# Flamingo gated layer on one core: row statistics of the FFN move to ScalarE, with reordered opening, weight loads and last tile

### What is the reference?

```python
x = x + tanh(g_xattn) * mixer(ctx, ctx, layernorm(x), ssm_kernel, D)      # causal long convolution of k*v per head, times q
# mixer: kv = einsum('bhil,bhjl->bijhl'); y = irfft(rfft(kv) * rfft(kernel)); out = einsum(y + kv*D, q)
x = x + tanh(g_ffn) * ffn(layernorm(x))

def ffn(inputs):                                   # [8, 512, 1024]
    x = residual = bf16(inputs)
    h = mx_layernorm(x, ln_w, ln_b)                # a second mean and variance of each row
    h = bf16(mx_quant(h) @ mx_quant(W1).T + b1)    # W1: 4096 x 1024; mx_quant: one exponent for 32 values, 8 bits
    h = mx_gelu(h)
    h = bf16(mx_quant(h) @ mx_quant(W2).T + b2)    # W2: 1024 x 4096
    return bf16(residual + h)
```

### What does the change do?

- FFN: the two statistics of each row tile go from VectorE (`bn_stats`, `bn_aggr`) to ScalarE (a sum of x, a sum of squares with `accum_out`, a scaling), at new places of its list; the one ScalarE normalisation between them moves with them.
- The order of the first layer 1 banks is another; VectorE quantises weight tile 6 right after its clip, and takes the first hidden peaks later.
- Opening: the gate is loaded first, the taps' high half is scaled and rounded in one operation, the first slab is loaded in two steps with a semaphore each, the first kk_hi cast runs ahead of the row statistics.
- Mixer jobs: the next raw weights are loaded right behind the store that frees their slot; ScalarE's clip runs ahead of its kk_hi rounding.
- Last tile: layer 2 makes first the left, then the right 512 columns, and each half is summed and stored by itself.

```diff
@@ mixer, sync
+            sp.dma_start(gate[:], ...).then_inc(gate_loaded, 16)
             sp.dma_start(taps[:, P:PADK], taps_in).then_inc(const_loaded, 16)
...
-            sp.wait_ge(taps_stored, 32)
-            load_slab(0)
+            sp.wait_ge(taps_stored[0], 16)
+            load_half(0, 0)
+            sp.wait_ge(taps_stored[1], 16)
+            load_half(0, 1)
             load_slab(1)
...
-                if h - 2 in quant_of and quant_of[h - 2] + 3 < JOBS - 1:
-                    load_job(quant_of[h - 2] + 3)
...
                     store_job(quant_of[h - 1])
+                    if quant_of[h - 1] + 3 < JOBS - 1:
+                        load_job(quant_of[h - 1] + 3)
@@ mixer, tensor (first stretch of head 0: all products of the slab's high half, then those of its low half)
+                if h == 0 and i == 0:
+                    order = [(d, c) for d, c in order if c < 2] + [(d, c) for d, c in order if c == 2]
@@ mixer, scalar
             squares(0)
+            high_half(0)
             ln_stats(0)
-            high_half(0)
...
                     squares(h + 1)
+                    if h in quant_of:
+                        job_clip(quant_of[h])
                     high_half(h + 1)
@@ mixer, vector
-            nc.vector.tensor_scalar(taps, taps, gate_tanh[:], None, ALU.mult).then_inc(taps_scaled, 1)
-            dve.wait_ge(taps_scaled, 1)
-            nc.vector.tensor_copy(taps_hi, taps).then_inc(taps_hi_ready, 1)
+            nc.vector.tensor_scalar(taps_hi, taps, gate_tanh[:], None, ALU.mult).then_inc(taps_hi_ready, 1)
@@ ffn
-    for b in range(FILL, banks + LAG):
-        first_banks += [(0, b)] if b < banks else []
-        first_banks += [(1, b - LAG)] if b >= FILL + LAG else []
+    first_banks = [(g, b) for g in range(2) for b in range(FILL, KEPT)]
+    for b in range(KEPT, banks):
+        first_banks += [(0, b)]
+        first_banks += [(1, (b + KEPT) // 2)] if (b - KEPT) % 2 == 0 else []
+    first_banks += [(1, b) for b in range(banks) if b >= FILL and (1, b) not in first_banks]
@@ ffn, tensor, layer2
+                if t == tiles - 1:
+                    c = part
+                    for k in range(HID // P):
+                        mm = nc.tensor.matmul(acc_ps[s][:, c * 512:(c + 1) * 512], hidden[g % 2][:, k, s * P:(s + 1) * P],
+                                              w2_rows(k)[:, c * 512:(c + 1) * 512], start=(k == 0), stop=(k == HID // P - 1))
+                    mm.then_inc(l2_ready, 1)
+                    return
@@ ffn, scalar (second_statistics has the same three operations, on n_bf)
+            def first_statistics(t):
+                i, u = t % GROUP, t - EARLY
+                x = xin[t % X_LOADS]
+                act.wait_ge(x1_loaded[u % X_LOADS], 16 * (u // X_LOADS + 1))
+                if u >= GROUP:
+                    act.wait_ge(hw_ready, u - GROUP + 1)
+                    act.wait_ge(rstd1, u - GROUP + 1)
+                nc.scalar.activation(n_bf[i][:], x, ACT.Identity, scale=-1.0 / L, accum_out=neg_mean1[i][:]).then_inc(mean1, 1)
+                ...
+                nc.scalar.activation(n_bf[i][:], x, ACT.Square, bias=neg_mean1[i][:], accum_out=spread1[:]).then_inc(sum1, 1)
+                ...
+                nc.scalar.activation(var_eps1[i][:], spread1[:], ACT.Copy, scale=1.0 / L, bias=EPS).then_inc(var1, 1)
...
-                        if g == 2 and b == 11:
-                            for s in range(GROUP):
-                                first_norm(GROUP * (g + 1) + s)
+                        if g == 2 and b == 3:
+                            first_statistics(GROUP * (g + 1))
+                        if g == 2 and b == 5:
+                            first_norm(GROUP * (g + 1))
+                        if g == 2 and b == 6:
+                            second_statistics(GROUP * (g + 1))
                     gelu(g, 3)
...
-                for s in range(GROUP):
-                    if g != 1 and g + 2 < groups:
-                        first_norm(GROUP * (g + 2) + s)
+                if g >= 2 and g + 2 < groups:
+                    for step in (first_statistics, first_norm, second_statistics):
+                        for s in range(GROUP):
+                            step(GROUP * (g + 2) + s)
@@ ffn, vector
             for j in range(KEPT, W_TILES):
                 weight_ints(j)
-                if j > KEPT:
+                if j > KEPT + 1:
                     weight_quant(j - 1)
                 weight_scales(j)
                 weight_clip(j)
-                if j in (KEPT, 11):
-                    peak(0, 0 if j == KEPT else 1)
+                if j == KEPT:
+                    weight_quant(j)
+                if j in (8, 12):
+                    peak(0, j // 4 - 2)
...
-                for s in range(GROUP):
-                    if 1 <= g and g + 1 < groups:
-                        second_statistics(GROUP * (g + 1) + s)
...
-                for s in range(GROUP):
-                    if g + 2 < groups:
-                        first_statistics(GROUP * (g + 2) + s)
```

More of the change, by code:

```diff
@@ L40 @@
 EARLY = 2 * GROUP
-LAG = 6
 W_TILES = 16
@@ L183, in mixer_block @@
         fill_ps += [y_ps[:, 512 * i:512 * i + 512].rearrange("p (a r) -> p a r", a=2) for i in (3, 4)]
-        const_loaded, taps_stored = sem("const_loaded"), sem("taps_stored")
+        const_loaded, taps_stored, gate_loaded = sem("const_loaded"), [sem("taps_hi_stored"), sem("taps_lo_stored")], sem("gate_loaded")
         ident_zero, ident_ready, half_ready = sem("ident_zero"), sem("ident_ready"), sem("half_ready")
-        pads_zeroed, taps_skip, gate_ready, taps_scaled = sem("pads_zeroed"), sem("taps_skip"), sem("gate_ready"), sem("taps_scaled")
+        pads_zeroed, taps_skip, gate_ready = sem("pads_zeroed"), sem("taps_skip"), sem("gate_ready")
         taps_hi_ready, taps_lo_ready = sem("taps_hi_ready"), sem("taps_lo_ready")
         slab_loaded = [sem("slab_loaded0"), sem("slab_loaded1")]
+        first_hi_loaded = sem("first_hi_loaded")
         k_loaded = [sem("k_loaded0"), sem("k_loaded1")]
@@ L230, in load_k, with load_half @@
                 sp.dma_start(k_ext[h % 2][:].rearrange("p n c -> p (n c)"), ctx_e[h]).then_inc(k_loaded[h % 2], 16)
+            def load_half(h, half):
+                src = bass.AP(tensor=scratch.tensor, offset=(h + half * HEADS) * PADK + 1, ap=[[1, P], [1, L]])
+                done = first_hi_loaded if h == 0 and half == 0 else slab_loaded[h % 2]
+                sp.dma_start(slab[h % 2][:, half, :].bitcast(F32), src).then_inc(done, 16)
             def load_slab(h):
                 for half in range(2):
-                    src = bass.AP(tensor=scratch.tensor, offset=(h + half * HEADS) * PADK + 1, ap=[[1, P], [1, L]])
-                    sp.dma_start(slab[h % 2][:, half, :].bitcast(F32), src).then_inc(slab_loaded[h % 2], 16)
+                    load_half(h, half)
             def load_w(n):
@@ L284, in _ @@
             sp.wait_ge(taps_hi_ready, 1)
-            sp.dma_start(scratch[0:HEADS, :], taps_hi.bitcast(F32)).then_inc(taps_stored, 16)
+            sp.dma_start(scratch[0:HEADS, :], taps_hi.bitcast(F32)).then_inc(taps_stored[0], 16)
             sp.wait_ge(taps_lo_ready, 1)
-            sp.dma_start(scratch[HEADS:2 * HEADS, :], taps_lo[:].bitcast(F32)).then_inc(taps_stored, 16)
-            sp.wait_ge(taps_stored, 32)
-            load_slab(0)
+            sp.dma_start(scratch[HEADS:2 * HEADS, :], taps_lo[:].bitcast(F32)).then_inc(taps_stored[1], 16)
+            sp.wait_ge(taps_stored[0], 16)
+            load_half(0, 0)
+            sp.wait_ge(taps_stored[1], 16)
+            load_half(0, 1)
             load_slab(1)
@@ L361, in conv_stretch @@
                 if i == 0:
-                    pe.wait_ge(slab_loaded[s], 32 * (h // 2) + 32)
                     pe.wait_ge(lo_ready, h + 1)
+                    if h == 0:
+                        pe.wait_ge(first_hi_loaded, 16)
+                    elif s == 0:
+                        pe.wait_ge(slab_loaded[s], 32 * (h // 2) + 16)
+                    else:
+                        pe.wait_ge(slab_loaded[s], 32 * (h // 2) + 32)
                     if h >= 1:
@@ L368, in conv_stretch @@
                 deepest = (end - 1) // PAIR
-                for d in range(deepest + 1):
-                    begin = max(first, d * PAIR)
[L371 to L374, removed]
+                terms_of = ((0, kk_hi), (0, kk_lo), (1, kk_hi))
+                order = [(d, c) for d in range(deepest + 1) for c in range(3)]
+                if h == 0 and i == 0:
+                    order = [(d, c) for d, c in order if c < 2] + [(d, c) for d, c in order if c == 2]
+                for n, (d, c) in enumerate(order):
+                    half, kk_part = terms_of[c]
+                    begin = max(first, d * PAIR)
+                    if h == 0 and i == 0 and (d, c) == (0, 2):
+                        pe.wait_ge(slab_loaded[0], 16)
```

(136 more changed lines are left out.)

28 lines of the change are left out of this document (1 added, 27 removed).

### What did one profiled run look like?

One profiled execution on the slowest core, in us unless ns is written; L12 is line 12 of the kernel. 1 busy time (PEld: TensorE's weight loads), 2 busy tenths in 40 slices (PEclk: granted clock), 3 DMA queues, 4 the chain that ended last, 5 costly groups with the idle time before them and its releaser, 6 DMA issues. The chain is left out here.

```text
span 1930.3 us, 28627 instructions
## 1 busy us (share of the span) xinstructions
PE 1854.4 (96%) x11432; PEld 1476.1 (76%) x11432; DVE 1625.8 (84%) x1866; ACT 1042.8 (54%) x1311; POOL 880.8 (46%) x645
## 2 busy tenths in 40 slices
PE   6999999999999989999987897999999999999998
PEld 5999889999998879998975566666667776666773
DVE  5888898989999979998859998988988888889843
ACT  5666656555668677776734345444454543444440
POOL 2888888788899889998940000000000000000000
PEclk9999999999999999999998998999999999999999
DMA  7665657777757587785758312112212212121112
GB/s 241 213 221 175 192 180 229 228 260 267 220 188 234 188 254 209 242 256 188 212 202 328 88 55 77 66 51 70 77 45 77 77 68 69 51 77 56 44 44 77
DMA packets 165477, 294.24 MB, mean 152 GB/s; under 512 B 106144, under 2 KB 106144, under 8 KB 157152
## 3 DMA queue, kind: packets, MB, share of 16 engines
q1 hardware_dynamic: 165344, 292.41, 46.9%
HBM read 222.05 MB, written 45.68 MB: 139 GB/s over the span
## 5 line engine op out<-in xcount | busy, mean ns | idle before, releaser
L372 PE MATMUL y_ps<-kk_hi,slab 128*128 128x352 f32 (+6 forms) x3328 | 882.9, 348 | 33.6 <-DMA slab<-taps_scratch 18.4
L372 PEld LDWEIGHTS y_ps<-kk_hi,slab 128*128 128x128 f32 x3328 | 598.3, 190 | 89.7 <-issue 26.2
L372 PE MATMUL y_ps<-kk_lo,slab 128*128 128x352 f32 (+6 forms) x1664 | 576.4, 346 | 0.0
L1073 PE MATMUL l_ps<-f_xq_T,w_rest 128*128 128x256 bf16 x3136 | 348.4, 273 | 7.8 <-DMA f_xq_T<-f_hq 6.3
L1073 PEld LDWEIGHTS l_ps<-f_xq_T,w_rest 128*128 128x128 bf16 x3136 | 307.3, 98 | 47.5 <-issue 6.7
L1136 ACT ACTIVATE arena<-l_ps,b_c 128x256 bf16<-128x256 f32 x496 | 207.2, 473 | 247.4 <-PE l_ps L1073 242.4
L854 POOL TENSOR_TENSOR terms<-terms 128x768 f32<-128x768 f32 x127 | 332.1, 2615 | 10.0
L372 PEld LDWEIGHTS y_ps<-kk_lo,slab 128*128 128x128 f32 x1664 | 315.5, 190 | 27.2
L1374 POOL TENSOR_TENSOR f_rstd<-f_var_eps,f_neg_half 128x1 f32<-128x1 f32 x28 | 15.3, 548 | 673.0 <-DVE f_var_eps L1194 673.0
L1091 PE MATMUL acc_ps<-raw_room,arena 128*128 128x512 bf16 x1024 | 226.2, 379 | 0.0
L1091 PE MATMUL acc_ps<-w_T,arena 128*128 128x512 bf16 x1024 | 226.2, 379 | 0.0
(11 more groups left out here) (147 smaller groups left out, 2298.3 us busy)
## 6 DMA issues: line engine op xcount, KB each, us to landing
slab<-taps_scratch SPq DMA_DIRECT2D x128, 512.0 KB, 4.9
arena<-in_w_m SPq DMA_DIRECT2D x32, 1024.0 KB, 7.0
arena<-x_scratch SPq DMA_DIRECT2D x60, 512.0 KB, 3.8
raw_room<-in_ctx_e SPq DMA_DIRECT2D x64, 384.0 KB, 3.4
arena<-in_w SPq DMA_DIRECT2D x22, 1024.0 KB, 6.9
x_tile<-in_x_t SPq DMA_DIRECT2D x32, 512.0 KB, 5.0
out_t<-arena SPq DMA_DIRECT2D x32, 512.0 KB, 2.6
w_scratch<-arena SPq DMA_DIRECT2D x22, 512.0 KB, 7.4
```

Source lines behind the costliest of these rows:

```text
L372: mm = nc.tensor.matmul(y_ps[:, at + begin - first:at + end - first], slab[s][:, half, d * P:(d + 1) * P], kk_part[s][:, begin - d * PAIR: ...
L1073: mm = nc.tensor.matmul(l1_ps[bank % L1_BANKS][:, a, :], w1_tile(b)[:, k, a * P:(a + 1) * P], inputs[:, k, :], start=(k == 0), stop=(k == ...
```

### What were the times without the change?

| What | Before |
|---|---|
| time, median of 3 runs (lowest to highest) | 1933.82 us (1930.59 to 1935.32) |
| the profiled execution: its own time, and its span | 1932.06 us, 1930.3 us |
| busy: PE, DVE, ACT, POOL | 1854.4 (96%), 1625.8 (84%), 1042.8 (54%), 880.8 us (46%) |
| window 30 to 1150 us (mixer and FFN opening), PE busy of 1120 us | 1079.93 us |
| window 1150 to 1210 us, PE busy of 60 us; granted clock | 48.89 us; 0.91 |
| windows 1210 to 1270 and 1270 to 1330 us, PE busy of 60 us each | 60.00 us |
| the same, DVE and ACT busy | 54.80 and 52.41; 25.16 and 25.04 us |
| 32 matmuls of layer 1 just after the wait at 1167 us, and in the next group | 5.72 and 3.66 us |
| 64 matmuls of layer 1 at 1103 us, and at 1229 us | 8.48 and 7.15 us |
| last matmul ends, last VectorE operation ends, span ends | 1923.92, 1927.22, 1930.3 us |
| ScalarE's three operations of row statistics on 128x1024, in the mixer | 1.06 + 0.19, 1.15 + 0.19, 0.20 us |
| start of the first kk_hi cast, start of the first x statistics | 11.18, 8.63 us |

### Did it help?

The edit saved 1.6% of the run time.

| | Before | After |
|---|---|---|
| time, median | 1932.46 us (1930.59 to 1935.32) | 1902.74 us (1901.54 to 1902.94) |
| ratio | | 0.9844, 95% interval 0.9827 to 0.9861 |
| span of the profiled execution | 1930.3 us | 1900.9 us |
| busy PE, DVE, ACT, POOL | 1854.4, 1625.8, 1042.8, 880.8 us | 1848.5, 1535.4, 1179.2, 1007.0 us |

What follows compares the result with a forecast made beforehand. The prediction took TensorE (96% busy) to bound the kernel; its terms, 3 + 7 + 7.6 + 13.1 + 1.6 + 0.7 = 33 us, gave 1901 us, range 1893 to 1913.

Steps and rivals of the forecast that it cites:

- later groups: FFN groups after group 3: gapless; ScalarE's new work, about 11 us per group, falls where it idles, so nothing gained or lost.
- Group 3: FFN group 3: the 11.1 us of waits for bias adds go, plus 2 of slow matmuls, 13.1 us in all.
- The jobs' loads: Mixer jobs: their new order moves slack that TensorE hardly waits for, 0 to 1 us, 0.7 in the sum.
- these 9 us: Mixer: TensorE's 9 us of waits for VectorE, outside the sum; the time would be lower if they also went.
- First banks: FFN's first layer 1 banks: VectorE's idle 3.0 us goes, fewer banks follow the last weight; group 0's layer 2 starts 7 us sooner.
- Group 2: FFN group 2: the 6.3 us wait for its turned input goes, plus 1.3 of slow matmuls, 7.6 us in all.
- Opening and end: Opening: first matmul's 18.4 us wait for the slab shrinks, about 3 us; last tile: sums on half the columns, 1.6 less.
- The other side: FFN: ScalarE's statistics delay bias adds in every later group, 3 us in each of 12 groups, 1937 us; chance of slower 0.02.

### Why was the prediction right, and which of its sizes were off?

The forecast was 1901 us in a range of 1893 to 1913, faster; 1902.74 us were measured. The sum was 33 us against 29.7 measured, and two of its terms were off by 6 us in opposite directions, so it came out closer than its steps were.

- **Main cause.** The largest part of the 29.7 us is the statistics of the FFN's rows leaving VectorE's list. With them, and the order of the hidden peaks that goes with them, put back the kernel took 1918.3 us instead of 1902.7, so this part of the change is worth 15.5 us. It acts through two waits of TensorE, in the second block's early groups: group 2's input, which came late because 7.4 us of statistics and a peak of 2.2 us stood ahead of it on VectorE (a wait of 8.7 us with both back, 0.5 without), and group 3's bias adds, which stood in ScalarE's list behind a normalisation whose statistics VectorE made only after 11 us of hidden quantisation (9.6 us, now 4.7). Both waits shrank, as forecast; how far, the next points say. In the later groups, where VectorE went from 47 to 40 us busy in each 55, TensorE lost and won nothing, also as forecast.
- **Group 3: mis-sized.** The forecast took all 11.1 us of waiting for bias adds, and 2 of slow matmuls, as gone. The traces give 7.2. The step that fell short is that ScalarE is held because it "sits 24 us in a normalisation": it named the first of two gates. The second was in the trace before, as a smaller wait of ScalarE for a reloaded input (5.6 us), 5.1 us after the first had ended, and partly hidden by it. Its buffer is freed by a sum that VectorE made behind the same quantisation. With that sum alone moved ahead of the quantisation the kernel took 1895.0 us, 7.8 less than the changed kernel, and group 3's layer 1 took 27.9 us instead of 34.3. With the statistics on VectorE, and both they and that sum ahead of the quantisation, group 3's layer 1 took 27.9 us too, but the kernel 1913.5: a wait of 6.0 us for bias adds came a group later, and the 8.7 us for group 2's input stayed. So order alone was enough in group 3; the rest went, in these runs, only with the statistics off VectorE.
- **The jobs' loads: mis-sized.** The forecast gave the mixer "0 to 1 us", on the ground that TensorE hardly waits for the jobs. The traces give 6.2 us, and with the raw weights loaded a head later again the kernel took 1910.5 us, 7.8 more. The rows were there: VectorE stood 5.5 and 5.2 us for raw weights before, once each, and behind each of the two stood a wait of TensorE of about 4 us for VectorE, with matmuls at a granted clock of 0.50 behind it. The forecast had named these 9 us as something that might also go, but not linked them to the load. The clip's new place had no part in it: put back, the kernel took 1903.8 us, with an interval that covers the changed one.
- **First banks.** Forecast 7 us, read from the traces 5.3. VectorE's idle 3.0 us went, so that the last weight tile was ready 2.9 us sooner after the start of the block, and two banks fewer behind it save 3.5: the banks took 57.9 us instead of 64.2. But then TensorE, which before went on without a wait, stood 1.0 us for the first hidden quarter of group 0, which VectorE finished that much behind the banks.
- **Group 2.** Forecast 7.6, read 5.4: the wait went as forecast, but in the same layer 1 a new one of 1.35 us for bias adds came. ScalarE's statistics of the next input, and a normalisation that waited 1.6 us for GpSimd, now stand between them, and with the statistics on VectorE this wait was absent.
- **Opening and end.** Forecast 3 and 1.6, read 3.4 and 1.9. With all products of the slab's high half first, TensorE started at 15.5 us, 0.2 after kk_lo was ready. No run undid these two alone; they and the first banks' share rest on the two timelines.
- **The other side.** The forecast's way to a slower kernel, ScalarE's statistics delaying the bias adds of every later group, did not come: TensorE was busy 55.00 of 55.00 us in each of two later windows. It came near: in group 3's stretch the normalisation of the pair's second tile waited 10.2 us for GpSimd, and ScalarE was done with the statistics 2.7 us before the next bias add was due.

The parts don't add up as if each stood alone. Without the statistics' move the wait for group 2's input is 8.7 us, more than the 6.3 of before, because the new order of the first banks lets TensorE come to it sooner: part of what the first banks give would be taken back there.

### What carries over to other kernels?

When an engine's list is held by a late item of another engine, look for the next item of that list that depends on the same late stretch. Removing the first wait gains only what lies between the two: a stall that several gates hold falls only when all are open, and here the second gate showed in the old trace as a short wait just behind the long one. When an engine off the critical path waits for a transfer, look whether one of the bounding engine's rare waits stands right behind it. And taking work from an engine that isn't the bound paid only in the stretches in which that engine lagged behind, not per unit of work taken.

### What did the runs show of the hardware that was not expected?

GpSimd's smallest operations became up to 12 and 23 times longer without being changed. Before, each of the 28 powers of 128x1 for the first statistics took 0.55 us, and each of the products that follow them 0.19. After, they took 3.0 and 2.0 us on average. One pair of them, in group 3's stretch (timeline of all engines):

```profile
1183.34 4.43 DVE L1329 TENSOR_TENSOR arena<-arena,kept_room 128x8192 int16<-128x8192 bf16 x1
1183.43 6.70 POOL L1441 TENSOR_TENSOR f_rstd<-f_var_eps,f_neg_half 128x1 f32<-128x1 f32 x1 [1.51 <-ACT f_var_eps L1149]
1187.80 2.29 DVE L1331 TENSOR_SCALAR arena<-arena 128x8192 bf16<-128x8192 int16 x1
...
1190.13 4.43 DVE L1333 TENSOR_TENSOR arena<-arena,kept_room 128x8192 bf16<-128x8192 bf16 x1
1190.21 4.39 POOL L1443 TENSOR_TENSOR f_shift<-f_neg_mean,f_rstd 128x1 f32<-128x1 f32 x1
...
1194.64 1.24 ACT L1169 ACTIVATE f_n<-arena,f_shift,f_rstd 128x1024 bf16<-128x1024 f32 x1 [10.15 <-POOL f_shift L1443]
```

The power starts 0.09 us after a quantising operation of VectorE and ends at 1190.13, when the second one has just ended (1190.09); the product that follows takes 4.39 us and ends with the third (1194.60 and 1194.56). ScalarE's wait of 10.15 us shows that this isn't only how the span is drawn. With the statistics on VectorE, GpSimd's small operations followed them in VectorE's order, which puts them beside VectorE's next short operations; with the statistics on ScalarE they can fall beside a quantising one. The Trainium skill, "SBUF — State Buffer", section "Who interferes with whom", has VectorE share one pair of ports with GpSimd under an exclusive lock: a VectorE operation with two inputs in SBUF contends with a GpSimd one that reads SBUF, and for VectorE's 2-port modes whoever issues first has the pair for the whole instruction. The trace agrees in that both GpSimd operations end 0.04 us after an operation of VectorE. The power, though, was not let through at the end of the first one (1187.77), 0.03 us before the second began. No run here took VectorE's operations away from beside the same GpSimd ones, so the lock itself is cited and not isolated.

TensorE's granted clock fell after the mixer's stalls. Before, TensorE waited 4.15 us, from 688.7 to 692.8:

```profile
692.82 0.57 PE L372 MATMUL y_ps<-kk_hi,slab 128*128 128x416 f32 x1 [4.15 <-DVE terms L674]
```

From 694 to 696 us the granted clock was 0.50, the lower of its two levels (1.2 GHz), and the matmuls of 128x416 started 0.35 us apart; in the changed kernel's trace, without the wait, they start 0.19 us apart. The ten of them from 692.82 to 696.30 took 3.5 us, against 1.9 at that spacing. So this wait cost about 1.6 us more than its own length (an estimate from these rows).
